# A language-model tower in one kernel: the order of ScalarE's copies, the first steps and the inverse roots in attention

### What does this kernel compute?

```python
h = layernorm(word_emb[ids] + pos_emb + type_emb[types]) * gamma + beta        # 16 sequences x 128 tokens, 256 wide
a = layernorm(h)
q, k, v = a @ Wq, a @ Wk, a @ Wv                                               # 16 heads of 16
q, k = layernorm(q) * qln_w + qln_b, layernorm(k) * kln_w + kln_b              # over each head
h = h + softmax(causal(q @ k.T / 4)) @ v @ Wo + bo
x2 = layernorm(h)
scores = softmax(x2 @ gate_w.T)                                                # 8 experts
sel = top_k(scores + expert_bias, 2)
for each token and each expert e of its two:
    r = x2 * scores[e]
    h = h + (silu(r @ w1[e]) * (r @ w3[e])) @ w2[e]                            # 256 -> 704 -> 256
```

### Which lines change?

In a step ScalarE takes the exponentials of banks 0 and 1, then copies out the outputs, then q and k, and then squares (before: bank 0, outputs, bank 1, squares, q and k). On GpSimd and VectorE the steps ahead of the first scores are written out one by one; there the work has another order. In the loop the two inverse roots of the first norm and of the last one are taken by one pair of instructions at the head of GpSimd's step. VectorE takes the squares' sums after the outputs, and scales q and k at the end of its step. TensorE transposes x2 ahead of the values, and in step 0 has 14 warming matmuls behind the scores. VectorE makes one more base row by itself (EARLY).

```diff
@@ -252,7 +252,7 @@
...
         LOOP = 3
-        EARLY = 4
+        EARLY = 5
@@ -415,55 +415,79 @@
...
                 link, clear = chain(pool, pool_chain)
-                first = isinstance(t, int) and t == -2
-                u = t - 2
-                if valid(u):
-                    pool.wait_ge(var_f, u + 1)
-                    power(2, rstd_f, link)
-                if first:
-                    qk_power(t + 2, link)
-                u = t + 4
-                if at_step(t, -1):
+                def power_e(u):
                     pool.wait_ge(var_e, u + 1)
                     power(0, rstd_e, link)
-                u = t + 5
-                if valid(u):
-                    gather(u, 1 - p, link)
-                    if at_step(t, -AHEAD):
-                        constants_1()
-                if at_step(t, 1 - AHEAD):
-                    constants_2()
-                u = t + 4
-                if valid(u) and not at_step(t, -1):
-                    pool.wait_ge(var_e, u + 1)
-                    power(0, rstd_e, link)
-                u = t + 2
-                if valid(u) and not first:
-                    qk_power(u, link)
-                u = t + 4
-                if valid(u):
+                def power_a(u):
                     pool.wait_ge(var_a, u + 1)
                     power(1, rstd_a, link)
-                for u in (t + 2, t + 3) if at_step(t, -1) else (t + 3,):
-                    if first or not valid(u):
-                        continue
+                def output_bias(u):
...
                     g.tensor_tensor(hu, hu, bo, ALU.add).then_inc(pool_bo, 1)
-                u = t + 5
-                if valid(u) and (not isinstance(u, int) or u >= EARLY):
-                    wait(pool, x_summed, u)
-                    link(g.tensor_copy(tcol[:, :], typesf[:, bass.ds(u, 1)]))
-                    link(g.tensor_scalar(x_base, type_diff, tcol[:, :], None, ALU.mult))
-                    g.tensor_tensor(x_base, x_base, pos_t0, ALU.add).then_inc(x_base_ready, 1)
-                if at_step(t, 0):
-                    constants_3()
+                if at_step(t, -5):
+                    gather(0, 0, link)
+                    constants_1()
+                elif at_step(t, -4):
+                    gather(1, 1, link)
+                    constants_2()
+                    power_e(0)
+                    power_a(0)
+                elif at_step(t, -3):
+                    gather(2, 0, link)
+                    power_e(1)
+                    power_a(1)
+                elif at_step(t, -2):
+                    qk_power(0, link)
+                    power_e(2)
+                    gather(3, 1, link)
+                    power_a(2)
+                    gather(4, 0, link)
+                elif at_step(t, -1):
+                    qk_power(1, link)
+                    power_e(3)
+                    for u in range(3):
+                        output_bias(u)
+                    power_a(3)
+                else:
+                    if not isinstance(t, int) or 2 <= t < B - 3:
+                        pool.wait_ge(var_a, t + 4)
+                        pool.wait_ge(var_f, t - 1)
+                        link(g.tensor_tensor(veps[:, 1:3], mv[:, 1:3, 1], eps[:, 1:3], ALU.add))
+                        g.tensor_tensor(rstd[:, 1:3], veps[:, 1:3], neghalf[:, 0:1].broadcast_to([P, 2]),
+                                        ALU.pow).then_inc(rstd_a, 1)
+                    elif valid(t - 2):
+                        pool.wait_ge(var_f, t - 1)
+                        power(2, rstd_f, link)
+                    elif at_step(t, 1):
+                        power_a(t + 3)
+                    if valid(t + 5):
+                        gather(t + 5, 1 - p, link)
+                    if valid(t + 4):
+                        power_e(t + 4)
+                    if valid(t + 2):
+                        qk_power(t + 2, link)
+                    if valid(t + 3):
+                        output_bias(t + 3)
+                    u = t + 5
+                    if valid(u):
+                        wait(pool, x_summed, u)
+                        link(g.tensor_copy(tcol[:, :], typesf[:, bass.ds(u, 1)]))
+                        link(g.tensor_scalar(x_base, type_diff, tcol[:, :], None, ALU.mult))
+                        g.tensor_tensor(x_base, x_base, pos_t0, ALU.add).then_inc(x_base_ready, 1)
+                    if at_step(t, 2):
+                        constants_3()
                 clear()
...
             attention(pool, step)
-            pool.wait_ge(rstd_f, B)
+            pool.wait_ge(x2_ready, B)
             pool.wait_ge(pv_done, B)
@@ -593,15 +617,12 @@
...
                     exponentials(0)
+                    exponentials(1)
                 if valid(t - 1):
                     outputs_out(t - 1)
-                if valid(t):
-                    exponentials(1)
-                if valid(t + 2) and not at_step(t, -1):
-                    squares(t + 2)
                 if valid(t + 1):
                     queries_and_keys_out(t + 1)
-                if at_step(t, -1):
+                if valid(t + 2):
                     squares(t + 2)
@@ -797,7 +818,59 @@
...
-                front = isinstance(t, int) and t < -1
+                def sum_rows(u, q, n):
+                    x = x_in[q][:, :]
+                    if isinstance(u, int) and u < EARLY:
+                        if u == 0:
+                            dve.wait_ge(prep_done, 1)
+                        v.scalar_tensor_tensor(x_base, type_diff, typesf[:, u:u + 1], pos_t0, ALU.mult,
+                                               ALU.add).then_inc(x_base_ready, 1)
+                    dve.wait_ge(x_base_ready, u + 1)
+                    dve.wait_ge(gathered[q], 16 * (n + 1))
+                    v.tensor_tensor(x, x, x_base, ALU.add).then_inc(x_summed, 1)
+                    dve.wait_ge(x_summed, u + 1)
+                    stats(link, x, 0, var_e)
+                def centered(u, q):
+                    dve.wait_ge(var_e, u + 1)
+                    v.scalar_tensor_tensor(tmp, x_in[q][:, :], mv[:, 0, 0:1], gamma, ALU.subtract,
+                                           ALU.mult).then_inc(x_used, 1)
+                def first_norm(u):
+                    dve.wait_ge(x_used, u + 1)
+                    dve.wait_ge(rstd_e, u + 1)
+                    link(v.scalar_tensor_tensor(row(u), tmp, rstd[:, 0:1], beta, ALU.mult, ALU.add))
+                if at_step(t, -4):
+                    sum_rows(0, 0, 0)
+                    dve.wait_ge(ld_small, 48)
+                    scale_queries()
+                    centered(0, 0)
+                    center_weights(0)
+                    first_norm(0)
+                    stats(link, row(0), 1, var_a)
+                    center_weights(1)
+                elif at_step(t, -3):
+                    normalize_a(0)
+                    sum_rows(1, 1, 0)
+                    centered(1, 1)
+                    first_norm(1)
+                    stats(link, row(1), 1, var_a)
+                elif at_step(t, -2):
+                    squared_sums(0)
+                    normalize_a(1)
+                    sum_rows(2, 0, 1)
+                    centered(2, 0)
+                    normalize_qk(0)
+                    first_norm(2)
+                    stats(link, row(2), 1, var_a)
+                elif at_step(t, -1):
+                    normalize_a(2)
+                    squared_sums(1)
+                    sum_rows(3, 1, 1)
+                    centered(3, 1)
                 if valid(t):
@@ -805,43 +878,29 @@
...
                     normalize_qk(1)
+                    first_norm(3)
+                    stats(link, row(3), 1, var_a)
                 if at_step(t, B + 1):
                     gate_scores(2, link)
-                if front and valid(t + 2):
-                    squared_sums(t + 2)
-                if front and valid(t + 3):
-                    normalize_a(t + 3)
-                u = t + 4
-                if valid(u):
-                    x = x_in[p][:, :]
-                    if isinstance(u, int) and u < EARLY:
-                        if u == 0:
-                            dve.wait_ge(prep_done, 1)
-                        v.scalar_tensor_tensor(x_base, type_diff, typesf[:, u:u + 1], pos_t0, ALU.mult,
-                                               ALU.add).then_inc(x_base_ready, 1)
-                    dve.wait_ge(x_base_ready, u + 1)
-                    dve.wait_ge(gathered[p], 16 * (half(4) + 1))
-                    v.tensor_tensor(x, x, x_base, ALU.add).then_inc(x_summed, 1)
-                    dve.wait_ge(x_summed, u + 1)
-                    stats(link, x, 0, var_e)
-                    if at_step(t, -4):
-                        dve.wait_ge(ld_small, 48)
-                        scale_queries()
+                if valid(t + 4) and valid(t):
+                    sum_rows(t + 4, p, half(4))
                 u = t - 2
...
```

(50 more changed lines are left out.)

### What did one profiled run look like?

One profiled execution on the slowest core, in us unless ns is written; L12 is line 12 of the kernel. 1 busy time (PEld: TensorE's weight loads), 2 busy tenths in 40 slices (PEclk: granted clock), 3 DMA queues, 4 the chain that ended last, 5 costly groups with the idle time before them and its releaser, 6 DMA issues.

```text
span 575.0 us, 12773 instructions
## 1 busy us (share of the span) xinstructions
PE 511.0 (89%) x4198; PEld 426.2 (74%) x4199; DVE 285.8 (50%) x709; ACT 262.0 (46%) x591; POOL 278.3 (48%) x528
## 2 busy tenths in 40 slices
PE   6658999999999986348999999999999999999991
PEld 2335666666666664228999999999999999999981
DVE  3766777777776667773333333333333333333330
ACT  1138878888788886105223333322333332233320
POOL 4677777677774311211544444444444444444442
PEclk9969999999999999659999999999999999999996
DMA  5007610110005667100211222221122222122221
GB/s 157 18 22 254 206 59 29 46 36 27 27 29 183 209 228 230 43 18 22 34 28 32 37 37 37 37 37 28 29 36 37 37 37 37 28 29 36 37 37 18
DMA packets 29480, 36.62 MB, mean 64 GB/s; under 512 B 7792, under 2 KB 23024, under 8 KB 29456
## 3 DMA queue, kind: packets, MB, share of 16 engines
q0 software_dynamic: 8352, 12.76, 12.8%
q1 hardware_dynamic: 20288, 22.51, 12.5%
q10 hardware_dynamic: 816, 1.06, 0.5%
HBM read 26.81 MB, written 9.50 MB: 63 GB/s over the span
## 4 chain that ended last, share of the span: by engine, by line
PE 79%; DVE 5%; ACT 5%; issue 4%; POOL 2%; DMA 2%; ACTq 0%; POOLq 0%; DVEq 0%
PE PS L1228 33%; PE PS L1239 17%; PE PS L1014 10%; PE PS L1100 7%; ACT work L542 3%; PE PS L1061 3%; PE PS L1179 3%; PE PS L1076 2%; PE PS L1053 2%; DMA x_pair<-word_dram,idx 1%; PE PS L1022 1%; DMA out_dram<-x_pair,dst_c 1%; DVE front L764 1%; ACT w_sb L579 0%; DVE st L700 0%
## 5 line engine op out<-in xcount | busy, mean ns | idle before, releaser
L1228 PEld LDWEIGHTS PS<-work,arena 128*128 128x128 f32 x1716 | 197.6, 192 | 3.9 <-ACT work L649 2.0
L1228 PE MATMUL PS<-work,arena 128*128 128x128 f32 x1716 | 198.1, 275 | 1.5 <-ACT work L649 1.5
L655 ACT ACTIVATE work<-PS 128x768 f32<-128x768 f32 x39 | 31.6, 811 | 197.2 <-PE PS L1228 197.2
L1239 PE MATMUL PS<-w_sb,work 128*128 x468 | 107.6, 379 | 0.7 <-DVE x_pair L989 0.7
L981 DVE TENSOR_TENSOR work<-work,PS 128x640 f32<-128x640 f32 x39 | 32.0, 821 | 139.5 <-ACT work L655 139.5
L1239 PEld LDWEIGHTS PS<-w_sb,work 128*128 128x128 f32 x468 | 85.9, 190 | 11.2 <-issue 1.1
L489 POOL DMA_INDIRECT out_dram<-x_pair,dst_c x39 | 79.9, 2050 | 21.9 <-POOL dst_c L488 20.5
L542 ACT ACTIVATE work<-PS,nmax 128x128 f32<-128x128 f32 x256 | 73.8, 390 | 3.2 <-DVE nmax L774 3.2
L488 POOL COPY dst_c<-dest_i 128x1 int32 (+1 forms) x39 | 7.1, 183 | 137.2 <-DVE x_pair L989 134.8
L645 ACT ACTIVATE arena<-w_sb 128x1408 f32 x40 | 55.1, 1378 | 17.7 <-DVE er_i L954 12.7
L1014 PE MATMUL PS<-ident,work 128*128 128x128 f32 x336 | 56.3, 282 | 6.7 <-ACT work L542 6.6
(11 more groups left out here) (145 smaller groups left out, 607.6 us busy)
## 6 DMA issues: line engine op xcount, KB each, us to landing
w_sb<-w_dram SPq DMA_DIRECT2D x16, 640.0 KB, 6.2
w_sb<-w_dram SPq DMA_DIRECT2D x8, 704.0 KB, 4.5
x_rows<-x SPq DMA_DIRECT2D x16, 128.0 KB, 1.8
out_dram<-arena SPq DMA_DIRECT2D x16, 128.0 KB, 1.8
w_sb<-w_dram SPq DMA_DIRECT2D x16, 64.0 KB, 6.3
w_sb<-w_qkv_dram ACTq DMA_DIRECT2D x1, 768.0 KB, 8.0
work<-x_rows,src_c POOLq DMA_INDIRECT x41, 2.8
out_dram<-x_pair,dst_c POOLq DMA_INDIRECT x39, 4.2
```

Of the source, the lines that this page charges most:

```text
L1228: last = n.matmul(up_ps[p][:, i, c, :], ws[p][:, k, at:at + P], xT_sb[p][:, k, :], start=(k == 0), stop=(k == DK - 1))
L1239: last = n.matmul(PS[:, 7, 0:D], hT_sb[p][:, i, :], w2_sb[:, bass.ds(e, 1), i, :], start=(i == 0), stop=(i == FK - 1))
```

### How long did it take before?

| | us |
|---|---|
| median of 3 runs (576.57 to 578.76) | 578.15 |
| the profiled execution | 576.94 |
| its span | 575.0 |
| TensorE busy in the span | 511.0 |
| VectorE busy | 285.8 |
| ScalarE busy | 262.0 |
| GpSimd busy | 278.3 |

### What was expected?

TensorE was taken to set the loop's pace, waiting on ScalarE. From 578.15 us, 6 us (0.5 us for each of 12 steps) and 3 us in front were subtracted, giving 569 us; predicted 569.2 us, range 565 to 574.5.

### What happened to the run time?

Change in run time: -2.8%.

The changed kernel took 561.04 us (median, 560.45 to 562.17), against 577.6 us for the kernel before in the same comparison: a ratio of 0.9715, 95% interval 0.9689 to 0.9742. That is 16.6 us less, where 8.95 us less had been forecast. The two profiled spans differ by 15.0 us (575.0 and 560.0 us).

The account below looks back on a forecast made before the run.

Parts of the forecast that it names:

- a ceiling from busy time: Loop step: TensorE, busy 11.52 of 12.08 us, sets the pace, so at most 0.56 us a step can be won.
- the idle times ahead of two copies: Loop, ScalarE: covering idle 0.29 us before the output copy and 0.26 us before the squares wins up to 0.55 us.
- x2's place as an extra: Loop, TensorE: transposing x2 ahead of the values takes a further wait from ScalarE; no separate size given.
- absorb a delay: Loop: squares' sums and inverse roots come about 1 us later; GpSimd's pair and later q and k scaling absorb it.
- VectorE's lateness: Loop: late q and k scaling delays transposes and maxima, 0.5 us a step over 12 steps, 584 us; slower by over 0.5%: 0.05.
- The front: Ahead of the loop: earlier first maxima and a faster q and k projection together save 3 us.
- The two terms: Front: first maxima about 1.2 us earlier; q and k projection loses 1.8 of 3.62 us if warming matmuls hold the clock.

### Why was the forecast wrong: the direction held, the loop's gain was twice its size?

**The main cause.** A step has four banks of scores; ScalarE takes the exponentials of the third, and TensorE then transposes them. The gain is in the loop, where these transposes come earlier: 12.55 of the 15.0 us between the two traces, 1.05 us in each of twelve steps. In the step read of each trace, they begin 8.27 us behind the start of the step's scores for 9.27 us before (108.93 - 100.66 and 117.53 - 108.26), and from there to the next step's scores it is 2.81 us in both. Three reorders do that together, and each is needed. Two bring the exponentials forward, from 8.08 to 7.08 us into the step: ScalarE's order (both first banks ahead of the copies, the squares last) and TensorE's transposes of x2, the second norm's rows, ahead of the values. The third, VectorE's sums of the squares behind the outputs' division, keeps TensorE from waiting for the outputs ahead of the third bank's transposes; with the sums put back, the exponentials came as early (7.08 us), but TensorE waited 1.03 us for the outputs and the transposes began 9.51 us into the step. With ScalarE's order put back alone the kernel took 573.48 us, with x2's transposes put back behind the values 570.66 us, with VectorE's sums put back ahead of the division 571.0 us, against 561.04 us with all of them and 577.6 us before. The losses (12.4, 9.6 and 10.0 us) add up to 32.0 us, nearly twice the gain of 16.6 us, because they are links of one chain and not parts of a sum. The three reorders, with VectorE's scaling of q and k last in its step as a fourth, but without GpSimd's pair of inverse roots, the new order of the first steps and the warming matmuls, put on the old kernel gave 565.44 us. Whether the fourth is needed was not tried by itself.

**The step that failed first: a ceiling from busy time.** The forecast said that TensorE is busy 11.52 of a step's 12.08 us, so that at most 0.56 us a step can be won. The step read became 1.00 us shorter, and TensorE is still idle for 0.26 us of it. TensorE's busy time over the twelve steps fell from 138.44 to 130.36 us, with 1370 and 1369 matmuls in the records; only 4.5 of the 12.55 us were time that showed as idle:

```profile
59.42:205.49 146.07, 138.44 (x1370) 94.55 (x1369) 108.26 (x297) 121.40 (x350) 94.23 (x244) 1.00 0.28 90
```

```profile
56.06:189.58 133.52, 130.36 (x1369) 95.45 (x1368) 108.17 (x297) 117.66 (x350) 89.86 (x234) 1.00 0.30 97
```

(Windows, before and after: length, busy of PE, PEld, VectorE, ScalarE, GpSimd, clock, DMA share, GB/s.) The rows of neighbouring groups overlap: in the changed kernel's step three groups of four transposes, each with a row of 0.60 us, begin at 105.73, 106.17 and 106.60 us, 0.43 to 0.44 us apart. So a row is longer than what the group costs in a stream, and the tail is seen in full only where a group stands alone. The chain of waits shows it on one stretch. Before:

```profile
113.46 1.31 PE PS L1014 x12
114.77 0.87 PE PS L1100 x4
115.64 0.39 PE PS L1014 x2
...
116.84 0.65 ACT work L542 x2
...
117.53 0.65 PE PS L1014 x4
118.18 0.23 PE PS L1053
```

and after:

```profile
105.89 1.53 PE PS L1060 x14
107.42 0.87 PE PS L1146 x4
108.29 0.22 PE PS L1060 x2
108.51 0.35 PE PS L1159 x4
108.85 0.23 PE PS L1099
109.08 0.50 PE PS L1060 x4
109.58 0.22 PE PS L1099
```

The columns are start, length and what held the chain. The two transposes of x2 cost 0.39 us alone and 1.53 - 1.31 = 0.22 us at the end of a stream of twelve; the four of the third bank cost 0.65 us behind ScalarE and 0.50 us behind TensorE's own work. From the first transposes to the end of the third bank's it was 118.18 - 113.46 = 4.72 us and is 109.58 - 105.89 = 3.69 us, and no piece of ScalarE is left in it. Its windows, before and after:

```profile
113.46:118.18 4.72, 4.40 (x31) 3.18 (x28) 3.42 (x10) 4.58 (x13) 2.68 (x9) 1.00 0.20 69
```

```profile
105.89:109.58 3.69, 3.69 (x31) 3.25 (x28) 2.77 (x9) 3.69 (x12) 1.89 (x6) 1.00 0.36 107
```

With 31 matmuls in it both times, TensorE was busy 4.40 us and then 3.69 us: 0.71 us of the step's 1.00 us came out of time that had counted as busy. The bound was not the share of busy time but the stream of TensorE with nearly no wait.

The Trainium skill, Perfetto Trace Analysis, section "Identifying the Most-Contended Engine", says that the busy share of matmuls is not a good measure of how close a kernel is to its roofline, and to use the share of the peak rate (MFU) and the weight loads' busy share in its place. This trace agrees on the first: with TensorE's matmuls busy 138.44 of 146.07 us (95%), the twelve steps still became 12.55 us shorter. The weight loads' share was 65% before (94.55 us) and 71% after (95.45 of 133.52 us). The section "Tensor Engine Instruction (MATMUL, LD_WEIGHTS)" of that page adds that a matmul's end in a profile is estimated and not observed; no run here shows the true end.

**The second: what a covered wait is worth.** The forecast took the idle times ahead of two copies, 0.29 and 0.26 us, 0.55 us together. From start to start the stretch tells more: before, ScalarE began the outputs' copy 1.44 us after the first bank (110.17 to 111.61) and the squares 1.40 us after the second (112.10 to 113.50). Both banks together now take 2.00 us to the start of the next copy (102.58 to 104.58). So the two covered waits gave 0.84 us on ScalarE. A bank's row is 1.14 us long, but a successor that waits for nothing starts 1.0 us behind its start; the idle time counts only from the end of the row. Another 0.15 us came from x2's copy (0.72 us, now 0.57 us behind the copy ahead of it). From 55 to 190 us of each trace, which is eleven steps before and twelve after, ScalarE's waits are these before (engine, line, what it waited for: us in total, times, longest):

```profile
ACT front L592 <- PE PS L1014: 14.5, 11, 1.4
ACT arena L566 <- PE PS L1076: 3.6, 11, 0.4
ACT w_sb L586 <- PE PS L1100: 3.1, 11, 0.3
ACT x2T L554 <- PE PS L1014: 0.7, 4, 0.2
```

and only this one after:

```profile
ACT front L616 <- PE PS L1060: 15.8, 12, 1.4
```

**The third: x2's place as an extra.** The forecast had the earlier transposes of x2 take "a further wait" off ScalarE and gave that no price. Before the change there was hardly such a wait (0.7 us in all, the last line of the first list above). But with x2's transposes put back behind the values the step is 11.98 us for 12.17 us before, so that they decide over most of the gain: with ScalarE's other copies moved up, x2's copy is the next to wait, by 0.72 us in the step read. The later place of VectorE's sums, which the forecast only had absorb a delay, is a link in the same way: without it the step is 11.96 us.

**VectorE's lateness, the way to a slower kernel.** The forecast's way to a slower kernel was that the scaling of q and k at the end of VectorE's step would delay the maxima. In the changed kernel it just fits: in the step whose scores began at 100.66 us the scaling began at 101.22 us, and the maxima at 101.85 us, right as the scores ended (101.83 us). VectorE's wait for the scores from 55 to 190 us, 9.0 us in eleven steps before, is 0.4 us in twelve after, so its slack at that place is used up. With the reorders alone on the old kernel it did not fit: in the step read there the maxima began 0.4 us after the scores had ended.

**The front.** 3 us were forecast for the part ahead of step 2 and 3.36 us are there, which is in part luck. The two terms have their sizes where they act: the first maxima begin 1.25 us earlier behind the start of the scores (1.2 us forecast), and the q and k projection of step 0 took 1.88 us for 3.62 us, by the clock, as forecast. But the second isn't worth its size in the kernel. From the scores of step 0 to those of step 2 it took 30.68 us before and 26.20 us after, 4.48 us less. Without the warming matmuls the projection was 3.62 us again at clock 0.50, yet this stretch took 27.16 us: the warming is worth 0.96 us in the traces and not 1.8 us, since over half of what the clock gives is lost again in step 1, where the maxima stand behind the scaling of q and k and VectorE waits 1.91 us for its root. That kernel took 561.58 us, 0.5 us more than with the warming and in another comparison, so that no gain in the kernel's time is shown for it. With the four reorders alone on the old kernel the stretch took 28.63 us, 2.05 us less than before; with everything but the pair of roots it took 26.29 us, so the pair has next to no part in it. The other 1.5 us are left for the new order of the first steps, which wasn't tried by itself. Against this stand 1.12 us lost ahead of the first scores, which the forecast didn't have and which the last section puts down to the clock.

### What carries over to other kernels?

Don't cap a gain with an engine's busy share. Follow the chain through one period, note at what offset from the period's start each link begins, and ask which link the others wait for; a wait can cost more than the idle time shows, since both the wait and the uncovered tail of the instruction go away with it (0.84 us for 0.55 us of idle time on ScalarE here). Where several reorders lie on one chain, price them as a chain: check what the next wait is once the first is gone, since any one missing link can hold nearly all of the gain. Warming matmuls are to be judged by the kernel's time and not by the clock.

### What did the runs show of the hardware that was not expected?

The first projection, at 17.5 to 18.3 us, has the same instructions ahead of it on TensorE in all of these kernels (32 warming matmuls from 5.3 to 5.5 us on, two transposes). In the profile of the kernel before and in two others it took 1.98 us at clock 1.00. In the profiled runs of the other five it took 3.21 to 3.68 us, at 0.74 to 0.86 for the stretch from 15 to 20 us. The first scores then began at 28.28 to 28.74 us in the first three and at 29.74 to 30.67 us in the five. The two changed kernels with the full clock (with x2's transposes or VectorE's sums put back) began their first scores at 28.43 and 28.28 us, earlier than the kernel before (28.74 us). So over 1 us in front goes with the clock that a profiled run happened to get, and the 1.12 us by which the changed kernel's first scores were late aren't the change's. The four reorders on the old kernel, with the old first steps and at 0.86, began them at 29.85 us, as the changed kernel did (29.86 us). The Trainium skill, TensorE: Matmul & The Clock Gate, section "What's actually happening", says that the point at which the clock changes shifts from run to run. These profiles show such a shift for one stream of instructions: the warming ended at 14.2 to 14.6 us in the three with the full clock, and at 13.7 to 13.9 or 15.0 to 15.2 us in the other five.
